# First layer of a two-layer graph network: the second linear step computed edge by edge, and the segment sum as a one-hot product into SBUF

## The edit

For the usual input (no tile spans 64 nodes or more) layer 0 takes a new path. The second product has the activations as weights (128 edges) and Wm2 as the moving side (256 columns), so its output has edges on partitions: 24 products of 256 columns per tile, and per bank of PSUM one product of two rows (high and low part of the bias) with 512 columns. ScalarE's relu writes the high part, VectorE the low part. A one-hot matrix from one compare (128x512) picks the node's place in its block of 128; 8 products of 258 or 256 columns per tile sum the edges of a node, with a column of ones that counts them. VectorE adds the result with two masks to `agg`, which stays in SBUF. Scans, turning back, the store of rows, the count of edges and the node stage's gather of rows are gone; the preparation of layer 1's segment ends moves from the node stage at the start to the head of the edge stage, where tables for slots, masks and bias are made too.

```diff
 # TensorE, per tile
-                        pairs = [(w, r, k) for w, r in ((wm2_hi, h1_hi), (wm2_lo, h1_hi), (wm2_hi, h1_lo)) for k in range(2)]
-                        for n, (w, r, k) in enumerate(pairs):
-                            last = pe.matmul(hid[m][:, :], w[:, k, P * m:P * m + P], r[:, q, k, :],
-                                             start=(n == 0), stop=(n == len(pairs) - 1))
+                    for c in range(2):
+                        at_least(pe, s_mlo, 2 * t - 2 + c + 1)
+                        pe.matmul(u_ps[c][:, :], ones[:, :], bias_r[:, :], start=True, stop=False)
+                        for jj in range(2):
+                            j = 2 * c + jj
+                            out, here = u_ps[c][:, H * jj:H * jj + H], slice(P * j, P * j + P)
+                            for k in range(2):
+                                pe.matmul(out, h1_hi[:, q, k, here], wm2_hi[:, k, :], start=False, stop=False)
+                                pe.matmul(out, h1_hi[:, q, k, here], wm2_lo[:, k, :], start=False, stop=False)
+                                last = pe.matmul(out, h1_lo[:, q, k, here], wm2_hi[:, k, :], start=False,
+                                                 stop=(jj == 1 and k == 1))
+                        last.then_inc(s_u, 1)
+                def segment_sum(t, s):
+                    q = s % 2
+                    pe.wait_ge(s_mlo, 2 * t + 2)
+                    pe.wait_ge(s_pick, t + 1)
+                    at_least(pe, s_add, 2 * t - 2)
+                    for j in range(G):
+                        pe.matmul(seg_ps[q][:, 0:W2], pick0[:, q, j, :], m_hi[:, q, j, :], start=(j == 0), stop=False)
+                        last = pe.matmul(seg_ps[q][:, 0:H], pick0[:, q, j, :], m_lo[:, q, j, :], start=False, stop=(j == G - 1))
+                    last.then_inc(s_seg, 1)
+                            if not ends(i, s, 1):
+                                pre_short(t + 1, (s + 1) % U)
+                            layer2_short(t, s)
+                            if not (isinstance(t, int) and t == 0):
+                                segment_sum(t - 1, (s - 1) % U)
 # ScalarE: copy_out (2 copies of 128x512 per tile) is gone; the second relu is
+                    act.activation(m_hi[:, q, 2 * c:2 * c + 2, 0:H], u_ps[c].rearrange("p (j f) -> p j f", f=H),
+                                   ACT.Relu).then_inc(s_mhi, 1)
 # VectorE
+                def message_low(t, s):
+                    q = s % 2
+                    for c in range(2):
+                        dve.wait_ge(s_mhi, 2 * t + c + 1)
+                        dve.scalar_tensor_tensor(m_lo[:, q, 2 * c:2 * c + 2, :], u_ps[c].rearrange("p (j f) -> p j f", f=H), 0.0,
+                                                 m_hi[:, q, 2 * c:2 * c + 2, 0:H].bitcast(F32),
+                                                 ALU.max, ALU.subtract).then_inc(s_mlo, 1)
+                def choose(t, s):
+                    q = s % 2
+                    here = slot[:, G * t:G * t + G] if isinstance(t, int) else slot[:, bass.ds(t * G, G)]
+                    at_least(dve, s_seg, t - 1)
+                    dve.tensor_tensor(pick0[:, q, :, :], lane[:, :].unsqueeze(1).to_broadcast([P, G, P]),
+                                      here.unsqueeze(2).to_broadcast([P, G, P]), ALU.is_equal).then_inc(s_pick, 1)
+                def add(t, s):
+                    b = dve.value_load(block_i[0:1, t:t + 1] if isinstance(t, int) else block_i[0:1, bass.ds(t, 1)],
+                                       min_val=0, max_val=NB - 1)
+                    dve.wait_ge(s_seg, t + 1)
+                    at_least(dve, s_add, 2 * t)
+                    for part, mask in enumerate((in_low, in_next)):
+                        here = agg[:, bass.ds(b * W2 + part * W2, W2)]
+                        dve.scalar_tensor_tensor(here, seg_ps[s % 2][:, 0:W2], col(mask, t), here,
+                                                 ALU.mult, ALU.add).then_inc(s_add, 1)
+                    tables()
+                    bias_rows()
+                    segment_ends()
+                    selection(0, 0, 0)
+                    selection(0, 1, 1)
+                    low_part(0, 0)
+                            low_part(t + 1, (s + 1) % U)
+                            selection(i + (s + 2) // U, t + 2, (s + 2) % U)
+                            message_low(t, s)
+                            choose(t, s)
+                            add(t - 2, (s - 2) % U)
+                            dve.tensor_scalar(ia[:, s, :], src[:, bass.ds((i * U + U + s) * G, G)], 1.0, None,
+                                              ALU.mult).then_inc(s_idx, 1)
+                def tables():
+                    dve.memset(agg[:, :], 0.0)        # 128 x 12900 float32
 # SyncE: the store of 512 KB and the load of keep (128 KB) per tile are gone
-                                sp.dma_start(keep[:, s, :], kr).then_inc(s_keep[s], 16)
-                                sp.wait_ge(s_out, 2 * t + 2)
-                                sp.dma_start(out, rowed[:, s % 2, :, :]).then_inc(s_st[s % 2], 16)
 # GpSimd: the fetch of one row of destinations per four tiles is gone
 # node stage: agg_sum from SBUF in place of the gathered row
-                            last = pe.transpose(bank[0][:, P * h:P * h + P], hg[:, u, P * h:P * h + P], ident)
+                            f0 = W2 * k + P * h
+                            last = pe.transpose(bank[0][:, P * h:P * h + P], agg[:, f0:f0 + P], ident)
```

More of the change, by code:

```diff
@@ L43 @@
 NR = -(-N // P)
+W2 = H + 2
 def at_least(eng, sem, value):
@@ L158, in program @@
         idx = sb("idx", [P, 2], I32)
-        s_turn, s_aggr, s_act_turn = sem("pool_turn"), sem("dve_aggr"), sem("act_turn")
-        bank = [ctx.enter_context(nc.psum_tensor(f"bank{i}", [P, 512], F32)) for i in range(8)]
+        s_turn, s_aggr = sem("pool_turn"), sem("dve_aggr")
+        psum = ctx.enter_context(nc.psum_tensor("psum", [P, 8, 512], F32))
+        bank = [psum[:, i, :] for i in range(8)]
         with ExitStack() as sx:
@@ L464, in program @@
+            floor, inverse = tmp("floor", [P, NB]), tmp("inverse", [P, NB])
+            pre = [bank[0:2], bank[6:8]]
             hid, back = bank[2:4], bank[4:6]
-            pre = [bank[0:2], bank[6:8]]
+            u_ps, seg_ps = bank[2:4], bank[4:6]
             s_idx = sem("l0_idx")
             s_g = [sem(f"l0_gather{s}") for s in range(U)]
-            s_keep = [sem(f"l0_keep{s}") for s in range(U)]
             s_rel = [sem(f"l0_rel{s}") for s in range(U)]
             s_win = [sem(f"l0_win{s}") for s in range(U)]
-            s_st = [sem(f"l0_store{s}") for s in range(2)]
@@ L472, in program @@
[L472 to L478, removed]
-                sem("c_" + x) for x in "coarse row_idx row rowf fine cnt deg_ps deg".split())
+            s_sel, s_pre, s_hi, s_lo, s_u, s_mhi, s_mlo = (sem("l0_" + x) for x in "sel pre hi lo u mhi mlo".split())
@@ new lines, in program @@
+            s_bias_r, s_pick, s_seg, s_add, s_const, s_bias_ps, s_bias = (
+                sem("l0_" + x) for x in "bias_r pick seg add const bias_ps bias".split())
+            s_lanes, s_first, s_ends, s_ended, s_turned, s_rank, s_split, s_w3, s_ww3 = (
+                sem("p_" + x) for x in "lanes first ends ended turned rank split w3 ww3".split())
+            s_keep = [sem(f"l0_keep{s}") for s in range(U)]
+            s_st = [sem(f"l0_store{s}") for s in range(2)]
+            s_h1, s_w2, s_h2, s_scan, s_out_ps, s_out, s_zero = (
+                sem("l0_" + x) for x in "h1 w2 h2 scan out_ps out zero".split())
@@ L480, in program @@
+            s_coarse, s_row_idx, s_row, s_rowf, s_fine, s_cnt, s_deg_ps, s_deg, s_end, s_hg = (
+                sem("c_" + x) for x in "coarse row_idx row rowf fine cnt deg_ps deg end hg".split())
             assert IT + 1 == NB
-            s_h1 = s_lo
             def ends(i, s, ahead):
@@ L487, in either @@
             def either(eng, short, long):
[L488 to L489 removed]
+                trail = eng.value_load(late[0:1, 0:1], min_val=0, max_val=N)
+                with eng.If(trail < 1):
                     short()
@@ L503, in fetch_row, with short, body, long @@
                         ap=row_idx[:, :], axis=0)).then_inc(s_row, 16)
-                def gathers(both):
+                def short():
+                    pool.iota(lane_i[:, :], pattern=[[1, P]], base=0, channel_multiplier=0).then_inc(s_lanes, 1)
+                    pool.iota(nth_i[:, :], pattern=[[1, WIN]], base=1, channel_multiplier=0).then_inc(s_lanes, 1)
+                    def body(i):
+                        for s in range(U):
+                            t = i * U + s
+                            pool.wait_ge(s_idx, t + 1)
+                            at_least(pool, s_pre, 2 * t - 2 * U + 2)
+                            pool.sem_inc(s_turn, 1)
+                            for j in range(G):
```

(244 more changed lines are left out.)

318 lines of the change are left out of this document (164 added, 154 removed).

## The program it belongs to

```python
# layer 0 (the change is in the edge part of this layer)
msg_in = concatenate([x[src], x[dst]], axis=-1)          # 100000 x 256
h = relu(msg_in @ Wm1 + bm1)                             # 100000 x 256
h = relu(h @ Wm2 + bm2)                                  # 100000 x 256
messages = h @ Wm3 + bm3                                 # linear, done after the sum in the kernel
agg = segment_sum(messages, dst) / clip(count, 1)[:, None]
upd = relu(concatenate([x, agg]) @ Wn1 + bn1) @ Wn2 + bn2
x = layernorm(x + x + upd)
# layer 1
msgs = x[dst] @ Wd + x[src] @ Ws + edge_weight[:, None] * ww + bm
agg = segment_max(msgs, dst)                             # 0 for nodes without edges
x = layernorm(x + relu(x @ W1a + agg @ W1b + b1) @ W2 + b2)
```

## Where the time went without the edit

| | |
|---|---|
| time, median of 3 (lowest to highest) | 2497.67 us (2494.16 to 2504.63) |
| the profiled execution: its own time, its span | 2499.51 us, 2497.5 us |
| busy over the span: PE / VectorE / ScalarE / GpSimd | 85% / 63% / 39% / 68% |
| layer 0 edge stage, 150 to 1270 us: granted TensorE clock, DMA share | 0.98, 0.82 at 235 GB/s |
| node stage, 1380 to 1450 us: PE busy, granted clock | 70.00 of 70.00 us, 1.00 |
| layer 1 edge stage, 1550 to 2400 us: GpSimd busy, granted clock | 644.16 of 850 us, 0.57 |

### Its profile

One profiled execution on the slowest core, in us unless ns is written; L12 is line 12 of the kernel. 1 busy time (PEld: TensorE's weight loads), 2 busy tenths in 40 slices (PEclk: granted clock), 3 DMA queues, 4 the chain that ended last, 5 costly groups with the idle time before them and its releaser, 6 DMA issues. The chain is left out here.

```text
span 2497.5 us, 47048 instructions
## 1 busy us (share of the span) xinstructions
PE 2133.3 (85%) x11064; PEld 1810.4 (72%) x11064; DVE 1572.0 (63%) x3403; ACT 967.3 (39%) x2024; POOL 1689.8 (68%) x1714
## 2 busy tenths in 40 slices
PE   7488888888888888888887977998998989899888
PEld 5366777777776776776766976786787877788777
DVE  5577887777787777777775654454444544444544
ACT  4355555555555555555555751111111111111111
POOL 3277777677777777777662337777777777777774
PEclk8799999999999999999998986556556565555655
DMA  9778888778788888878784433333333333333332
GB/s 310 240 227 237 243 243 238 232 230 234 232 236 240 233 233 241 244 225 242 212 225 122 130 101 80 83 84 81 84 83 82 84 81 82 83 81 84 82 82 53
DMA packets 338431, 414.81 MB, mean 166 GB/s; under 512 B 50575, under 2 KB 289986, under 8 KB 338376
## 3 DMA queue, kind: packets, MB, share of 16 engines
q1 hardware_dynamic: 269448, 243.19, 32.0%
q0 software_dynamic: 68928, 170.98, 26.3%
HBM read 283.26 MB, written 130.72 MB: 166 GB/s over the span
## 5 line engine op out<-in xcount | busy, mean ns | idle before, releaser
L515 POOL DMA_INDIRECT ga<-a_t,ia x784 | 824.0, 1051 | 337.5 <-issue 211.4
L1111 POOL DMA_INDIRECT gp<-p_t,ia x784 | 747.6, 954 | 260.0 <-issue 212.9
L726 DVE TENSOR_TENSOR_SCAN sc<-keep,sc,h 128x512 f32<-128x512 bf16 x392 | 488.2, 1275 | 108.6 <-ACT h L671 106.6
L1306 ACT COPY rowed<-bank 128x512 f32<-128x512 f32 x196 | 114.9, 586 | 861.6 <-PE bank L1218 861.6
L671 ACT ACTIVATE h<-bank,bm 128x512 f32<-128x512 f32 x392 | 270.0, 689 | 313.5 <-PE bank L613 313.5
L1355 DVE TENSOR_TENSOR_SCAN sc<-pen,sc,bank 128x512 f32<-128x512 bf16 x196 | 250.6, 1279 | 203.0 <-PE bank L1209 202.3
L716 DVE SCALAR_TENSOR_TENSOR h_lo<-bank,h_hi 128x512 fp32r<-128x512 f32 x392 | 262.4, 689 | 162.4 <-ACT h_hi L665 161.4
L592 PE MATMUL bank<-sel,win 128*128 128x512 f32 x392 | 195.0, 497 | 192.1 <-DMA ga<-a_t,ia 191.3
L1227 PEld LDWEIGHTS bank<-pick,rowed 128*128 128x128 f32 x1568 | 342.1, 320 | 0.8 <-DVE pick L1363 0.7
L1227 PE MATMUL bank<-pick,rowed 128*128 128x64 f32 x1568 | 339.4, 395 | 0.3 <-issue 0.3
L665 ACT ACTIVATE h_hi<-bank 128x512 fp32r<-128x512 f32 x392 | 235.2, 600 | 246.4 <-PE bank L570 227.2
(11 more groups left out here) (183 smaller groups left out, 2772.9 us busy)
## 6 DMA issues: line engine op xcount, KB each, us to landing
scan_t<-rowed SPq DMA_DIRECT2D x196, 512.0 KB
keep<-keep_t SPq DMA_DIRECT2D x196, 128.0 KB
rel<-rel_t SPq DMA_DIRECT2D x196, 128.0 KB
win<-bb_t SPq DMA_DIRECT2D x392, 64.0 KB
pen<-pen_t SPq DMA_DIRECT2D x196, 128.0 KB, 3.0
bb_t<-bb_s SPq DMA_DIRECT2D x10, 1280.0 KB, 7.2
ga<-a_t,ia POOLq DMA_INDIRECT x784
gp<-p_t,ia POOLq DMA_INDIRECT x784
```

Of the source, the lines that this page charges most:

```text
L515: pool.indirect_dma_start(ga[:, s, j, :], None, a_t, bass.IndirectOffsetOnAxis(ap=ia[:, s, j:j + 1], axis=0)).then_inc(s_g[s], 16)
L726: dve.tensor_tensor_scan(sc[:, q, h, :], keep[:, s, :], h2[:, q, h, :], sc[:, 1 - q, h, T - 1:T], ALU.mult, ALU.add).then_inc(s_scan, 1)
L1111: pool.indirect_dma_start(gp[:, s, j, :], None, p_t, bass.IndirectOffsetOnAxis(ap=ia[:, s, j:j + 1], axis=0)).then_inc(s_g[s], 16)
```

## On the chip

The edit cost 1.2% of the run time.

The changed kernel takes 2529.64 us (median of 4, 2523.64 to 2531.48), the kernel before 2500.07 us (median of 4). The ratio is 1.0115 (95% interval 1.0087 to 1.0144): slower by 1.2%. The profiled execution took 2523.64 us, its span is 2521.5 us, 24.0 us longer than the span before.

A forecast was written before the change was run, and what follows sets the result against it. GpSimd's gathers were taken to bound layer 0 edges before, TensorE or VectorE after, at about 5.95 us a tile. 2498 - 41 (196 tiles) + 12 (edge head) - 7 (node stage) = 2462 us; predicted 2460 us, range 2395 to 2545 us.

The forecast's parts named there:

- the way to slower that was named: Layer 0 edges: 128-column weight load not hidden behind 256-column product, 0.16 us pitch, TensorE 6.7 us a tile, about 2605 us; slower 0.24.
- That GpSimd's gathers paced the stage before, and that the change takes this away: Layer 0 edge stage: gathers set the 6.16 us tile; without row fetch and with less DMA GpSimd needs about 5.2 us.
- That the pace passes to TensorE or VectorE: Layer 0 edge stage after the change: TensorE 5.8 us a tile, VectorE 5.6 us before any wait.
- its tie to TensorE: Layer 0 edge stage: VectorE and TensorE, close and tied through ScalarE, should run at about 5.95 us a tile.
- the 0.5 us of issue put down for the register load: VectorE in each layer 0 edge tile: about 0.5 us of issue, counted within its 5.6 us.
- 24 products of 256 columns in 3.0 us: TensorE in each layer 0 edge tile: 0.12 to 0.135 us a product, 3.0 us for all 24.
- Two bias products in 0.47 us: TensorE in each layer 0 edge tile: two bias products take 0.47 us of its 5.8 us.
- the other TensorE terms: TensorE per layer 0 edge tile, besides bias: pre-activation 1.3 us, 24 products 3.0 us, eight segment products 1.0 us.
- TensorE's terms for the kernel before: Layer 0 edge tile before: pre-activation 1.3 us, twelve products 2.85 us, eight turns 1.0 us, given as 5.3 us.
- the tile before was taken as 6.16 us: Layer 0 edge stage before the change: 146 tiles in 900 us, 6.16 us each.
- The tables and the clearing of the sums: Head of the edge stage: both added there, net about 12 us later.
- At the node stage's start 7 us were expected: Node stage: loses the gather's start and the edge counting, about 7 us earlier.

## Afterwards

### Why the prediction was wrong

The forecast was 2460 us, faster; measured were 2529.64 us, slower by 1.2%, inside the stated range of 2395 to 2545 us, but on the other side of the kernel before. That the range holds the time is luck: the way to slower that was named (weight loads that do not hide, below) did not come, and the kernel whose bias products do cost what was forecast takes 2388.2 us, under the range's lower end.

**The main cause of the outcome.** The bias of the second linear step is added by two products of two rows per tile, between products of 128 rows. TensorE loses its overlap at each change between the two: the product ahead is followed after 0.20 us (0.117 us is usual there), the two-row product after 0.43 us (0.23 us for its 512 columns), the first product behind it after 0.23 us (again 0.117 us is usual), and the weight load of that first product starts together with it where others start 0.12 us ahead. Two such products cost 1.25 us a tile, and the tile gets 0.72 us shorter when they are given 128 rows. With 128-row products in their place (zeros below the two rows) and nothing else changed in the loop, the kernel takes 2388.2 us, ratio 0.9535 to the kernel before; 141 us of 2529.64 us hang on the row count. With the two small products side by side, and so half the changes, 2445.66 us. With 64 rows 2523.34 us, no better than two. The Trainium skill ("TensorEngine Tiling (Array Packing)", Key Properties) says that changing the tiling mode, not just the tile, drains the TensorE; that a product on 2 or 64 rows counts as such a mode is my reading, and the gaps and the run with half the changes agree with it.

**That GpSimd's gathers paced the stage before, and that the change takes this away: borne out by the traces, not tested.** GpSimd's gathers became shorter (1057 to 950 ns), its row fetches went, and it now waits 222.7 us of 900 for indices. In the kernel before it waited only 63.5 us of 900 for indices and 26.2 us for TensorE to free buffers, and TensorE waited 123.7 us for gathered rows. No run changed the gathers of the kernel before.

**That the pace passes to TensorE or VectorE: right for TensorE, wrong for VectorE.** TensorE is busy for all of 900 us. VectorE was taken to be nearly as full (5.6 us a tile), and its tie to TensorE to cost 0.15 us. The durations of its instructions were sized well (692, 681 and 479 ns for 689, about 700 and about 450), their sum was not: VectorE is busy for 627.02 us over 142 tiles, 4.42 us a tile, as successive instructions overlap (two low parts start 0.60 us apart at 0.68 us each) and the 0.5 us of issue put down for the register load does not show (no idle time before the first add). Nothing hung on it: with one of its adds left out the tile stays at 6.39 us, and with the bias products left out the tile went down to 5.47 us, below the 5.6 us that were taken for VectorE's floor.

**24 products of 256 columns in 3.0 us: right.** They follow at 0.117 us each, 2.8 us and the edges beside the two-row products. The rival that was named (a weight load that does not hide behind 256 columns, 0.16 us each) did not come: the loads start 0.117 us apart too. The slowdown came by another door than the one that was watched.

**Two bias products in 0.47 us: the step that failed.** They were priced by their columns, from the distance of two 512-column products on 128 rows. They cost 1.25 us. The 0.78 us between the two times 196 tiles is 153 us: the forecast of 5.95 us a tile with this term at its measured size, and without the 0.15 us for VectorE, is 6.58 us, where 6.39 was measured; the other TensorE terms were slightly too high (5.11 us without bias for 5.3). With 128 rows the two products do cost 0.48 us, and the tile then takes 5.67 us and not 5.95. So the rest of the sum was 0.28 us too high: 0.15 us for VectorE's tie and 0.2 us in the other TensorE terms, less the 0.08 us a tile that TensorE waits there (5.67 - 5.59).

**Two slips in the working.** TensorE's terms for the kernel before (1.3, 2.85 and 1.0 us) add up to 5.15 us, not 5.3; the forecast does not use that sum. And the tile before was taken as 6.16 us where the starts give 6.21, which would have added 10 us to the forecast saving.

**Head and end of the edge stage.** The tables and the clearing of the sums were to cost 12 us and cost 1.6: VectorE needed 25 us for them and the preparation moved there, from 86.9 to 111.8 us, but the stage began 13.5 us sooner, as the preparation had left the stage before it, and the kernel before had stood about 10 us for its first gathered rows. At the node stage's start 7 us were expected and 7 came, and 4.9 us more inside it.

### What to carry to other kernels

Price a product of few rows by what stands beside it: between products on all 128 rows it cost its columns and the overlap at both of its edges, here 0.62 us for 512 columns at full clock where 0.24 was due. With the unused rows filled with zeros the product cost its 0.24 us and no more, and the kernel 141 us of 2530 less; where that is not possible, put the small products side by side (2445.66 us here). And when a change moves the bound to an engine that was nearly full, read that engine's start times product by product before summing it up by columns.

### What the runs showed of the hardware that was not expected

The edge costs above: ahead of a product of 2 or 64 rows 0.08 to 0.09 us, behind it 0.20 us and then 0.11 us more, 0.39 us in all; no difference between 2 and 64 rows. The weight load itself is as long for 2 rows as for 128 (182 for 188 ns in the groups), as the Trainium skill has it ("TensorE: Matmul & The Clock Gate", LDWEIGHTS (loading the stationary operand)): its length goes by the columns, not the rows. What is lost is its overlap: at the two-row product and behind it the load starts with its product.

The first gather of the changed kernel's edge stage takes 14.48 us, where the others take about 1 us. It overlaps VectorE's clearing of the sums and ends 1.0 us behind it, and it is as long (14.41 to 14.48 us) in all five experiments. The clearing covers 13158 columns, not the 12900 of the comment in the diff. (Timeline; start us, duration us.)

```profile
87.98 14.48 POOL L477 DMA_INDIRECT ga<-a_t,ia  x1 [0.83 <-DVE ia L935]
90.46 11.02 DVE L868 MEMSET agg_sum<- 128x13158 f32 x1 [2.68 <-issue]
102.77 0.96 POOL L477 DMA_INDIRECT ga<-a_t,ia  x1 [0.30 <-issue]
```

The Trainium skill ("SBUF — State Buffer", SBUF: two separate sides) describes a pair of ports shared by VectorE, in some of its modes, and GpSimd, which one of them holds for a whole instruction while the other waits. The end of the gather behind the clearing fits that, if the clearing runs in such a mode. But the gather is recorded as starting 2.48 us ahead of the clearing, longer than a whole later gather, so something else may have held it up first; no run takes them apart. It did not delay the stage: the first product waited for VectorE's selection, which came at 111.78 us.
